# Attention and routed experts: rows scattered in place, slots worked out on VectorE, the last batches counted in smaller units

## What was changed

The residual and the normed rows are written by VectorE straight to where they stay (xr, and rows, which now has 132 columns with the row's number in column 128), and both scatters of a batch read them there; ScalarE's copies keep_residual, keep_normed, keep_top and stage_group go. The running count (carry) starts at each expert's own base in a slot tensor of 8,192 rows an expert, negative for first choices, so that the absolute value of rank plus base is the slot; VectorE gets it with a product and one reduction, and GpSimd's 14 small instructions of a group go. Nothing is skipped at the scatter. Both copies of a row carry the same number, and GpSimd adds 4 to those of second choices when an expert's chunk is loaded. The last group of four batches is counted as units of two, one and one, each in the step in which its last batch's choice is made, and the scatters of a unit begin one step after its count, not two; those of the last whole group go out in two steps and not three.

```diff
...
-    SCATTERED = 16 * TOP_K * G
     FAR = 100000
+    UNITS = [(G * g, G) for g in range(NG - 1)] + [(B - 4, 2), (B - 2, 1), (B - 1, 1)]
+    COUNT_STEPS = (9, 13, 17, 21, 25, 27, 30, 32, 33, 34)
...
-    slots_d = dram("slots_d", (E * 2 * CAP, RW), F32)
+    slots_d = dram("slots_d", (E * 2 * N, RW), F32)
...
-        count_step = {4 * q + 9 if q < 4 else (25, 28, 31, 35)[q - 4]: q for q in range(NG)}
+        unit_of_step = {step: q for q, step in enumerate(COUNT_STEPS)}
         def counted(j):
-            q = count_step.get(j.base)
-            return None if q is None else At(q)
+            return unit_of_step.get(j.base)
...
-            slot_parts = slots_d.rearrange("(q p a b) w -> q p a (b w)", q=FILLS, p=P, b=4)
+            fills_of_one = FILLS // E
+            slot_parts = [slots_d[bass.ds(e * 2 * N + N - CAP + i * 4 * P, 4 * P), :].rearrange("(p b) w -> p (b w)", b=4)
+                          for e in range(E) for i in range(fills_of_one)]
...
+                    sp.dma_start(slot_parts[q], empty[:].rearrange("p b w -> p (b w)")).then_inc(s["fills"], 16)
...
-                sp.dma_start(br[u], slots_d[bass.ds(window[0] + u % NCH * CH, CH), :]
+                sp.dma_start(br[u], slots_d[bass.ds(window[0] + (1 + u % NCH * CH), CH), :]
...
+            for k, sign in ((0, -1), (1, 1)):
+                pool.iota(carry[:, k * E:(k + 1) * E], [[sign * 2 * N, E]], base=sign * (N - 1 + k), channel_multiplier=0,
+                          allow_small_or_imprecise_dtypes=True).then_inc(s["rt"], 1)
+            pool.iota(lowest[:], [[2 * N, E]], base=N - 1 - CAP, channel_multiplier=0,
                       allow_small_or_imprecise_dtypes=True).then_inc(s["rt"], 1)
-            pool.memset(carry[:], 0.0).then_inc(s["rt"], 1)
-            pool.memset(stage[:, :, :, D + 1:RW], 0.0).then_inc(s["rt"], 1)
-            pool.iota(ids[:].rearrange("p k (g t) -> p k g t", t=G), [[G, TOP_K], [P * TOP_K * G, NG], [1, G]], base=0,
-                      channel_multiplier=TOP_K * G).then_inc(s["rt"], 1)
+            pool.iota(seat[:], [[-2 * N, E], [P, 2 * NCH]], base=1 - N, channel_multiplier=1,
+                      allow_small_or_imprecise_dtypes=True).then_inc(s["rt"], 1)
+            pool.memset(rows[:, :, D + 1:RW], 0.0).then_inc(s["rt"], 1)
+            pool.iota(rows[:, :, D:D + 1].bitcast(I32).rearrange("p (g t) o -> p g (t o)", t=G),
+                      [[P * TOP_K * G, NG], [1, G]], base=0, channel_multiplier=TOP_K * G).then_inc(s["rt"], 1)
...
-            def slots_of_group(q):
-                cols = bass.ds(q.times(4), G)
-                pool.wait_ge(s["rkg_done"], q.times(1, 1))
-                pool.tensor_tensor(rkm[:], rkg[:], ohg[:], ALU.mult).then_inc(s["rkm_done"], 1)
-                pool.wait_ge(s["rkm_done"], q.times(1, 1))
...
-            def scatter_group(q, rows_):
+            def scatter_unit(q, rows_):
+                b0, n = UNITS[q]
                 if 0 in rows_:
-                    pool.wait_ge(s["staged"], q.times(2, 2))
-                    pool.wait_ge(s["ids_staged"], q.times(2, 2))
-                    pool.wait_ge(s["slotg_done"], q.times(4, 4))
+                    if q == 0:
+                        pool.wait_ge(s["fills"], 16 * FILLS)
+                    pool.wait_ge(s["slot_done"], q + 1)
                 for row in rows_:
-                    t, k = row // TOP_K, row % TOP_K
-                    pool.indirect_dma_start(slots_d, bass.IndirectOffsetOnAxis(ap=slotig[:, t, k:k + 1], axis=0),
-                                            stage[:, k, t, :], None, bounds_check=E * 2 * CAP - 1, oob_is_err=False
+                    b, k = b0 + row // TOP_K, row % TOP_K
+                    pool.indirect_dma_start(slots_d, bass.IndirectOffsetOnAxis(ap=slot[:, b, k:k + 1], axis=0),
+                                            rows[:, b, :], None, bounds_check=E * 2 * N - 1, oob_is_err=False
                                             ).then_inc(s["sc1"], 16)
-            scatter_rows = {1: (0, 1, 2), 2: (3, 4, 5), 3: (6, 7)}
+            whole = {1: (0, 1, 2), 2: (3, 4, 5), 3: (6, 7)}
+            hurried = {1: (0, 1, 2, 3), 2: (4, 5, 6, 7)}
...
-                for back in (4, 3, 2):
+                for back in (3, 2, 1):
                     q = counted(j + (-back))
-                    if q is not None and q.base < NG - 1:
-                        scatter_group(q, scatter_rows[back - 1])
+                    if q is None:
+                        continue
+                    share = whole if q < 6 else hurried
+                    if q < 7 and back in share:
+                        scatter_unit(q, share[back])
+                    elif q >= 7 and back == 1:
+                        scatter_unit(q, range(TOP_K * UNITS[q][1]))
                 if u == 3 and g is not None:
                     third_k(g)
                 if u == 3 and g is not None and g.base < NG - 1:
                     deviations(g + 1)
-                q = counted(j + (-1))
-                if q is not None:
-                    slots_of_group(q)
-            slots_of_group(At(NG - 1))
-            scatter_group(At(NG - 1), range(TOP_K * G))
...
             def scatter(of, u):
+                if there(of, u):
+                    if u == 0:
+                        pool.wait_ge(s["aside_done"], 1)
+                    pool.wait_ge(br_in[u], of(16, 16))
+                    ids = br[u][:, :, D:D + 1].bitcast(I32)
+                    pool.tensor_tensor(ids, ids, aside[:, bass.ds(of(4 * NCH, 2 * u), 2), :], ALU.add
+                                       ).then_inc(s["ids_done"], 1)
                 if there(of, u - 2):
                     v = u - 2
+                    pool.wait_ge(s["ids_done"], of(2 * NCH, v + 1))
...
-            def keep_residual(b):
-                act.copy(xr[:, bass.ds(b.times(1), 1), :], x1[b.base % 2][:].unsqueeze(1)).then_inc(s["x1_kept"], 1)
-            def keep_normed(b):
-                act.copy(rows[:, bass.ds(b.times(1), 1), :], xs[b.base % 2][:].unsqueeze(1)
-                         ).then_inc(s["xs_kept"], 1)
-            def keep_top(b):
-                col = bass.ds(b.times(1), 1)
-                act.copy(tv[:, :, col], top8[:, 0:TOP_K].unsqueeze(2)).then_inc(s["top_kept"], 1)
-                act.copy(ti[:, :, col], idx8[:, 0:TOP_K].unsqueeze(2)).then_inc(s["top_kept"], 1)
-            def stage_group(q):
-                act.wait_ge(s["xs_kept"], q.times(4, 4))
-                need(act, s["sc1"], q.times(SCATTERED))
-                for k in range(TOP_K):
-                    act.copy(stage[:, k, :, 0:D], rows[:, bass.ds(q.times(4), G), :]).then_inc(s["staged"], 1)
...
-                need(dve, s["top_kept"], twice(b))
-                dve.max(out=top8[:], in_=logits).then_inc(s["top_done"], 1)
+                dve.max(out=top8[:, b.base, :], in_=logits).then_inc(s["top_done"], 1)
...
-                dve.max_index(out=idx8[:], in_max=top8[:], in_values=logits).then_inc(s["idx_done"], 1)
+                dve.max_index(out=idx8[:, b.base, :], in_max=top8[:, b.base, :], in_values=logits
+                              ).then_inc(s["idx_done"], 1)
...
-                need(dve, s["x1_kept"], b.times(1, -1))
-                need(dve, s["xs_done"], b.times(1, -1))
-                if b.base == 0:
-                    dve.wait_ge(s["xbo"], 1)
-                dve.tensor_tensor(x1[i][:].unsqueeze(1), bank[5][:, 128:256].unsqueeze(1),
-                                  xr[:, bass.ds(b.times(1), 1), :], ALU.add).then_inc(s["x1_done"], 1)
+                dve.wait_ge(s["xbo"], b.group() + 1)
+                dve.tensor_tensor(xr[:, b.base, :], bank[5][:, 128:256], xr[:, b.base, :], ALU.add
+                                  ).then_inc(s["x1_done"], 1)
...
                 dve.wait_ge(s["rstd_done"], b.times(1, 1))
-                need(dve, s["xsT_ps"], b.times(1, -1))
-                need(dve, s["xs_kept"], b.times(1, -1))
-                dve.tensor_scalar(xs[i][:], x1[i][:], mv[:, 0:1], rstd[:], ALU.subtract, ALU.mult
+                dve.tensor_scalar(rows[:, b.base, 0:D], xr[:, b.base, :], mv[:, 0:1], rstd[:], ALU.subtract, ALU.mult
...
+            def one_hot_unit(q):
+                b0, n = UNITS[q]
+                dve.wait_ge(s["idx_done"], b0 + n)
...
                 for k in range(TOP_K):
-                    dve.tensor_tensor(ohg[:, :, k * E:(k + 1) * E],
-                                      ti[:, k, bass.ds(q.times(4), G)].unsqueeze(2).to_broadcast([P, G, E]),
-                                      ioE[:].unsqueeze(1).to_broadcast([P, G, E]), ALU.is_equal
+                    dve.tensor_tensor(ohg[:, 0:n, k * E:(k + 1) * E],
+                                      idx8[:, b0:b0 + n, k:k + 1].to_broadcast([P, n, E]),
+                                      ioE[:].unsqueeze(1).to_broadcast([P, n, E]), ALU.is_equal
                                       ).then_inc(s["ohg_done"], 1)
...
+            def rank_unit(q):
+                n = UNITS[q][1]
```

(139 more changed lines are left out.)

70 lines of the change are left out of this document (8 added, 62 removed).

## The computation

```python
def reference(x, ctx_1024, ...):
    x = x + _L0_xattn_ref(_layernorm(x, axis=-1), ctx_1024, ctx_1024, ...)
    x = x + _L0_ffn_ref(_layernorm(x, axis=-1), L0_ffn_w_g, L0_ffn_c_fc, L0_ffn_c_proj)
    return x

# _L0_xattn_ref: 16 heads of 8 columns
    scores = jnp.einsum('bhqd,bhkd->bhqk', Qh, Kh) / jnp.sqrt(jnp.float32(Dh))
    attn = jax.nn.softmax(scores, axis=-1)
    ctx = jnp.einsum('bhqk,bhkd->bhqd', attn, Vh)
    return out @ Wo + bo

# _L0_ffn_ref: N = 4096 rows, E = 8 experts, two choices each, capacity 1280 rows of an expert
    logits = xf @ w_g.T
    top_logits, top_idx = jax.lax.top_k(logits, TOP_K)
    router_probs = jax.nn.softmax(top_logits, axis=-1)
    oh = jax.nn.one_hot(top_idx, E, dtype=jnp.int32)
    oh_t = oh.transpose(1, 0, 2).reshape(TOP_K * N, E)      # all first choices before all second ones
    pos = jnp.cumsum(oh_t, axis=0).reshape(TOP_K, N, E).transpose(1, 0, 2)
    rank = jnp.sum((pos - 1) * oh, axis=-1)
    valid = rank < capacity
    buf = jnp.zeros((E, capacity, C)).at[top_idx, rank_c].add(contrib)
    h = jnp.square(jax.nn.relu(jnp.einsum('ecd,edf->ecf', buf, c_fc)))
    expert_out = jnp.einsum('ecf,efd->ecd', h, c_proj)
    out = jnp.sum(expert_out[top_idx, rank_c] * probs_masked[..., None], axis=1)
```

## Where the time went without the edit

| | |
|---|---|
| time, median of 3 runs | 481.38 us (478.58 to 481.82) |
| profiled execution | 478.88 us, its span 477.1 us |
| busy share of the span | TensorE 77%, VectorE 62%, ScalarE 52%, GpSimd 53% |
| costliest scatters into the slots | x64, 64.7 us of GpSimd, 1011 ns of one |

### One profiled run, no edit

The page is one execution under the profiler, slowest core; times in us unless marked ns, Lnnn a source line. Parts: engine busy times, 40 slices in busy tenths (PEclk is TensorE's granted clock), DMA queues, the critical chain, the costliest instruction groups (busy, mean ns, idle before and its releaser), DMA issues. The chain is left out here.

```text
span 477.1 us, 12698 instructions
## 1 busy us (share of the span) xinstructions
PE 369.1 (77%) x4281; PEld 321.0 (67%) x4281; DVE 295.6 (62%) x888; ACT 247.3 (52%) x652; POOL 252.8 (53%) x426
## 2 busy tenths in 40 slices
PE   2453799999999998989988920099999999999700
PEld 1332577787877776777766610099999999999700
DVE  6741778888879788787856320054555564655547
ACT  2112066776677677666646521045565555655344
POOL 3826323241676767676547677415555565555610
PEclk9999999999999999999979755579999999999965
DMA  5979969998773959758720101233424333341168
GB/s 147 355 203 191 283 215 292 268 258 182 153 163 110 214 124 189 157 100 197 159 78 30 38 28 34 64 105 101 136 74 121 102 88 107 95 122 47 33 256 273
DMA packets 80262, 70.29 MB, mean 147 GB/s; under 512 B 6365, under 2 KB 68071, under 8 KB 80208
## 3 DMA queue, kind: packets, MB, share of 16 engines
q1 hardware_dynamic: 75600, 61.20, 51.9%
q0 software_dynamic: 4608, 8.40, 5.6%
HBM read 31.50 MB, written 39.26 MB: 148 GB/s over the span
## 5 line engine op out<-in xcount | busy, mean ns | idle before, releaser
L688 POOL DMA_INDIRECT result_d<-rows x80 | 77.7, 971 | 71.6 <-ACT rows L870 43.9
L972 DVE TENSOR_REDUCE mxt<-bank 128x4 f32<-128x512 f32 x128 | 87.1, 683 | 24.3 <-PE bank L1278 23.1
L744 ACT ACTIVATE pr<-bank 128x512 f32<-128x512 f32 x128 | 76.2, 597 | 34.2 <-PE bank L1293 33.8
L1456 PE MATMUL bank<-w,v_all 128*128 128x128 f32 x640 | 77.7, 275 | 0.0
L1456 PEld LDWEIGHTS bank<-w,v_all 128*128 128x128 f32 x640 | 74.7, 192 | 0.0
L646 POOL DMA_INDIRECT slots_d<-stage,slotig x64 | 64.7, 1011 | 17.9 <-issue 17.9
L1292 PE MATMUL bank<-qs,ks 96*128 96x128 bf16 x512 | 70.7, 224 | 1.1 <-issue 1.1
L1293 PE MATMUL bank<-nT,pick 96*128 96x128 bf16 x512 | 70.5, 223 | 0.0
L1166 DVE SCALAR_TENSOR_TENSOR v_all<-bank,v_all 128x512 f32<-128x512 f32 x80 | 54.6, 690 | 21.8 <-ACT v_all L862 20.8
L862 ACT ACTIVATE v_all<-bank 128x512 f32<-128x512 f32 x80 | 47.8, 597 | 17.2 <-PE bank L1422 12.9
L1292 PEld LDWEIGHTS bank<-qs,ks 96*128 96x128 bf16 x512 | 55.0, 108 | 0.2 <-ACT pr L744 0.2
(11 more groups left out here) (150 smaller groups left out, 741.4 us busy)
## 6 DMA issues: line engine op xcount, KB each, us to landing
slots_d<-empty SPq DMA_DIRECT2D x40, 264.0 KB, 6.8
qs<-q_stack_d SPq DMA_DIRECT2D x16, 384.0 KB, 6.1
ks<-k_stack_d SPq DMA_DIRECT2D x16, 384.0 KB, 7.6
rows<-slots_d SPq DMA_DIRECT2D x40, 132.0 KB, 2.8
result_d<-zeros SPq DMA_DIRECT2D x8, 512.0 KB, 8.3
k_stack_d<-kp SPq DMA_DIRECT2D x8, 384.0 KB
q_stack_d<-qp SPq DMA_DIRECT2D x8, 384.0 KB
w<-in_L_ffn_c_fc SPq DMA_DIRECT2D x9, 256.0 KB
```

The lines of the kernel that those rows point to most:

```text
L688: pool.indirect_dma_start(result_d, bass.IndirectOffsetOnAxis(ap=br[v % (2 * NCH)][:, t, D:D + 1].bitcast(I32), axis=0), ys[v % NCH][:, t, ...
L744: act.activation(pr[c][:], bank[2 + c % 2][:], ACT.Exp, scale=SCALE).then_inc(s["ex"], 1)
L972: dve.tensor_reduce(mxt[b.base % 2][:, HC * c:HC * c + HC], bank[c % 2][:].rearrange("p (h k) -> p h k", h=HC), AX.X, ALU.max).then_inc(s[ ...
L1456: mm = pe.matmul(bank[6 + i][:, t * D:(t + 1) * D], sq[i][:, f * CH + t * P:f * CH + (t + 1) * P], w2[w][:, f * D:(f + 1) * D], start=f == ...
```

## Measured

Change in run time: -3.5%.

The kernel after took 459.78 us (median of 4, 456.64 to 460.69), with the kernel before at 479.98 us in the same series; the ratio of the two, taken chip by chip, is 0.9645 (0.9608 to 0.9682), which puts the 481.38 us of the table above at 464.3 us. The traced execution took 460.69 us, its span is 458.9 us, against 477.1 us.

What follows compares the result with a forecast made beforehand. Only GpSimd's list of scatters was taken to bound the hand-over from attention to the experts. 481.4 us less 15 us there and 2 us in attention gave 464.4 us, range 460 to 469.5.

Steps and rivals of the forecast that it cites:

- The main term: Hand-over from attention to experts: GpSimd's last scatter ends at 291 instead of 305.6 us, a gain of about 15 us.
- The hand-over's list: GpSimd after attention's last steps, from about 274.6 us: twelve scatters make 15.2 us, the last deviation adds about 1 us.
- The last batch's slots: End of attention: normed row waits until about 281 us, count and slot follow 4.5 us later, while GpSimd is busy.
- From the last scatter to the first transpose: Between GpSimd's last scatter and the first expert transpose: 4.3 us before, and it stays so.
- The experts and the last part: Everything after the hand-over: left alone, with no gain or loss counted.
- the added id instruction: In each expert chunk: it lies on a GpSimd list that waits for results anyway, so no cost counted.
- The credit for the copies: Attention: ScalarE loses four small copies a batch; of TensorE's 9.1 us wait for nT, 2 us credited.
- The feared cost of counting in the same step: Attention's ten counting steps: TensorE and VectorE held up, spreading to 18 us, giving 484 us; slower by over 1%: 0.02.

Runs made afterwards that it cites:

- the old schedule: Kernel after with the earlier counting steps, last group whole, scatters two steps after the count over three steps: 461.35 us, ratio 0.9676; run again 461.30 us, ratio 0.9701.

## Afterwards

### Why the prediction was right, and which step of it missed

The prediction was 464.4 us from 481.4 us: 15 us from an earlier end of GpSimd's scatters, 2 us from copies that ScalarE loses. The measured ratio 0.9645 (0.9608 to 0.9682) puts it at 464.3 us; a second series gave 0.9597 (0.9541 to 0.9654), or 462.0 us. The main term was right for the reason given. That the sum came out within 0.1 us is in part luck: in the first trace the hand-over gave 13.4 us and not 15, and attention 4.2 us and not 2, in good part because the new schedule shortened its steps, which the prediction had only as a danger.

**The main cause is GpSimd's list at the hand-over.** The first expert chunk is loaded when the last of 64 scatters has landed, and near the end GpSimd issues scatters without a break. Before the change that list held, besides the scatters, 14 small instructions for each group, and it began late. With rows in place and slots on VectorE kept, but the old schedule and those 14 instructions put back, the kernel took 474.7 us, close to the 476.7 us of the kernel before beside it; without the 14 instructions it took 461.35 us. Of these 13.3 us the traces show 7.1 us in the hand-over, between the last attention output copy and the first expert transpose, and 4.4 us in the last two attention steps, where VectorE waits for GpSimd behind the same instructions. In the schedule of the kernel after, they cost 41 us (497.7 against 456.5 us). VectorE does their work in two: its multiply took 0.23 us and its reduction 0.22 us where GpSimd's multiply took 0.32 us and the three additions 0.25, 0.21 and 0.20 us. The Trainium skill, page "GPSIMD Engine Reference", section "Key points", puts VectorE at about twice GpSimd's speed in elementwise work; these rows show 1.4 times for the multiply. What a group really cost was the chain, 3.3 to 4.2 us in which no scatter was issued. The first two rows are the kernel before, the third is the kernel after:

```profile
291.51 0.32 POOL L604 TENSOR_TENSOR rkm<-rkg,ohg 128x64 f32<-128x64 f32 x1
292.89 1.14 ACT L784 COPY stage<-rows 128x512 f32<-128x512 f32 x2 [8.74 <-DMA slots_d<-stage,slotig]
```

```profile
150.85 0.23 DVE L1008 TENSOR_TENSOR rkm<-rkg,ohg 128x64 f32<-128x64 f32 x1
```

The second row shows why the rows had to be scattered in place as well. ScalarE's staging of the last group waited until the previous group's scatters had landed and ended at 294.03 us, 2.5 us behind GpSimd's last scatter before it (291.51 us). It lay beside the 14 instructions (to 294.8 us) and cost little by itself; with these gone it would have been the next thing that holds the list. No run here separates the two.

**The hand-over's list took the time forecast, and began later than forecast.** Twelve scatters and one deviation after the attention's last steps were to take 16.4 us. They took 16.1 us, from 271.82 to 287.94 us. But they began 3.9 us behind the last attention output copy (267.97 us) where 2.4 us were taken (272.15 to 274.6 us), and so the whole hand-over went from 37.75 to 24.34 us, 13.4 us instead of 15; in a second trace of the kernel after they began 2.4 us behind it, and the hand-over was 23.11 us. Its parts in the traces: the small last units 4.8 us (29.14 with one unit of four), earlier counts and scatters 1.9 us (31.03), the small instructions 7.1 us (38.14, against 37.75 before). What the prediction added up as one term is these three; the middle one is hardly more than the 1.2 us by which two traces of one kernel differ.

**The last batch's slots were ready in time.** They were forecast some 4.5 us behind its normed row, while GpSimd is still busy. They were ready 4.1 us behind it (277.74 to 281.80 us), and its scatters began at 285.70 us. That needed the small units: with one unit of four, GpSimd stood idle for 4.91 us and then had eight scatters left, and the kernel took 465.3 us.

**From the last scatter to the first transpose** 4.3 us were taken as unchanged, and it was 4.4 us (287.94 to 292.31 us); the load is issued 2.1 us after GpSimd's row ends. The Trainium skill, page "Perfetto Trace Analysis", section "Summary: the profiler window per engine type", says that such a row of GpSimd ends with the descriptors and hides the movement of the data; those 2.1 us agree with it. The experts and the last part took 166.6 us instead of 167.2 us, as forecast: the added id instruction is 0.19 us beside a list that waits.

**The step that missed is the attention stage: 2 us were credited, all of it to the copies that ScalarE loses, and nothing to the new schedule.** The stage gave 4.2 us in the first trace: 3.2 us in the steps up to batch 26 and 1.7 us in the last ones, less 0.8 us by which it began later. The credit for the copies was sound, in its cause and its size: with copies of the same size put back into the kernel after, TensorE's wait for ScalarE's copy nT rose from 1.7 to 8.2 us (9.1 us in the kernel before), and the steps up to batch 26 took 1.8 us more; the kernel took 457.3 us, which cannot be told from 456.5 us without them. What was left out is 3.3 us of steps that the schedule gave. With the old steps put back, and no copies, batches 0 to 26 took 171.5 us, as before (171.4), instead of 168.2 us; so the 1.8 and the 3.3 us depend on each other and do not simply add up to the 3.2 us measured.

The steps of batches 14, 18 and 22 alone differ by 3.4 us: they took 7.51, 7.50 and 7.13 us with the old steps and 6.42, 6.43 and 5.85 us in the kernel after. In the old schedule two scatters of a group stand ahead of the third part of k (kp) on GpSimd, and kp then meets VectorE's work on the slots. First the kernel with the old steps, then the kernel after:

```profile
148.50 1.58 DVE L1005 TENSOR_TENSOR rkm<-rkg,ohg 128x64 f32<-128x64 f32 x1
148.80 1.18 POOL L511 TENSOR_TENSOR kp<-kr,kp 128x512 bf16<-128x512 f32 x1
```

```profile
148.24 1.15 POOL L511 TENSOR_TENSOR kp<-kr,kp 128x512 bf16<-128x512 f32 x1
```

VectorE's product of 0.23 us took 1.58 us and ended 0.1 us behind kp (150.08 and 149.98 us), and so it did at 177.30 and 205.12 us. In the kernel before, the VectorE instruction beside kp was another one (nparts_pad), and it took 1.22 instead of 0.17 us at 150.04 us. In the kernel after kp has ended before the product starts at 150.85 us; the VectorE instruction that runs beside it, the one that writes the normed rows, took 0.63 instead of 0.33 us. No run moves kp alone, so this cause is read from the traces and not shown by an experiment.

The feared cost of counting in the same step was there and did not spread: 0.35 us at batch 9 (6.79 instead of 6.44 us), in which TensorE waits 0.67 us for the table of choices ohg. At batches 13 and 17 the steps are 0.5 us longer, but with the old scatter steps and the same count they are longer by only 0.1 us, so most of that belongs to the schedule too.

**The new schedule also costs something, at batch 29.** The groups counted at steps 25 and 27 both have scatters in step 28, five in a row where the steps around it have three, and the deviation stands behind them:

```profile
252.32 0.97 POOL L594 DMA_INDIRECT slots_d<-rows,slot  x1 [0.30 <-issue]
254.24 0.35 DVE L972 TENSOR_SCALAR rows<-xr,mv,rstd 128x128 f32<-128x128 f32 x1 [1.77 <-POOL rstd L583]
254.88 0.30 PE L1275 MATMUL bank<-ident,rows 128*128 128x128 f32 x1 [1.46 <-DVE idx L924]
```

VectorE had the variance ready at 251.25 us, GpSimd took it up at 253.31 us, VectorE waited 1.77 us for the result and TensorE 1.46 us. Batch 29 took 6.99 to 7.04 us in all four traces with these steps and the slots on VectorE, and 5.61 to 5.67 us in the kernel before and in the three traces with the old steps. In three of the four the granted clock fell behind it (0.63, 0.64 and 0.50 over five microseconds) and batch 30 took 7.4 to 7.6 us; in the fourth, the one with the copies put back, the clock stayed full and batch 30 took 5.42 us. This is where the old steps win back 5.5 of the 11.7 us that they lose elsewhere.

What stays open: whether the fall of the clock follows from that wait, and what counting the sixth group at step 28 again, with all else as it is, would give. No run here has it.

### What to carry to other kernels

When a stage can start only after the last of many scatters, count what the issuing engine has in its list behind the last inputs: here a scatter is 1.27 us and the 14 instructions of 0.2 to 0.3 us beside a group's eight were worth 13 us of the kernel. Move address arithmetic off that engine first, then cut the last units small so that its list never runs dry; here the new schedule gained 4.8 us with the first and lost 23 us without it (497.7 against 474.7 us). And before pulling issues forward, look which step of the pipeline already has that engine's other work: scatters moved one step earlier made a step 1.1 us shorter without any engine doing less, and five of them in one step made another 1.4 us longer. A wait that disappears is not a gain of its own length: TensorE waited 6.5 us less for nT without the copies, and the steps were 1.8 us shorter.

### What was not expected

- One kernel gives two times. The kernel after took 9.76 us for batch 27 in one trace and 5.64 us in another, and the old schedule 9.53 and 5.57 us. In the longer one of the kernel after, TensorE stops for 2.5 us with no releaser named, and over the next five microseconds the granted clock is 0.73, a mean of its two levels of 1.2 and 2.4 GHz; rows of the same matmul behind the stop take 0.31 instead of 0.22 us:

```profile
236.10 0.22 PE L1230 MATMUL bank<-nT,pick 96*128 96x128 bf16 x1
238.83 0.22 PE L1229 MATMUL bank<-qs,ks 96*128 96x128 bf16 x1 [2.51 <-issue]
...
240.54 0.31 PE L1229 MATMUL bank<-qs,ks 96*128 96x128 bf16 x1
```

- So a difference of 4 us between the spans of two single traces proves nothing here. The medians do better, and so do the pieces up to batch 26 and from the last attention output copy to the first expert transpose, as they leave that place out; they agree within 0.4 and 1.2 us between two traces of one kernel.
- The small instructions cost 13 us in one schedule and 41 us in another. In the tighter one they lengthen the steps all through attention too (17.3 us up to batch 26): together with three scatters they exceed a step, and VectorE waited 15.7 us for GpSimd's deviation in five places.
